# Scan stage of a two-layer network: decay factors in SBUF, state sums divided anew among the engines

**Profiler page.** One profiled execution on the slowest core, in us unless ns is written; L12 is line 12 of the kernel. 1 busy time (PEld: TensorE's weight loads), 2 busy tenths in 40 slices (PEclk: granted clock), 3 DMA queues, 4 the chain that ended last, 5 costly groups with the idle time before them and its releaser, 6 DMA issues.

```text
span 614.5 us, 9389 instructions; the slowest of 8 cores (606.4 to 614.5 us)
## 1 busy us (share of the span) xinstructions
PE 504.1 (82%) x3736; PEld 328.4 (53%) x3736; DVE 427.4 (70%) x701; ACT 286.4 (47%) x363; POOL 296.7 (48%) x212
## 2 busy tenths in 40 slices
PE   2999798999899998979989576556666665889997
PEld 2857665555557775654434254344444444575486
DVE  4267397989796235578576899999999999363011
ACT  1223023344336767645543655665566655445300
POOL 1000414999994001001004799999999998203000
PEclk9989599999899999998995858999888888899999
DMA  8964775200000000000001110010110000000001
GB/s 219 231 221 137 227 193 168 61 4 1 4 1 4 2 2 3 1 2 0 3 0 50 54 70 35 35 69 34 35 68 35 35 35 0 1 2 0 0 22 47
DMA packets 19889, 32.45 MB, mean 53 GB/s; under 512 B 4259, under 2 KB 12963, under 8 KB 19843
## 3 DMA queue, kind: packets, MB, share of 16 engines
q1 hardware_dynamic: 18614, 30.73, 16.9%
q10 hardware_dynamic: 1232, 1.12, 0.5%
HBM read 24.25 MB, written 1.21 MB: 41 GB/s over the span
## 4 chain that ended last, share of the span: by engine, by line
PE 52%; DVE 29%; issue 11%; ACT 3%; DMA 3%; SPq 2%; DVEq 0%; ACTq 0%
DVE arena L1344 8%; DVE arena L1332 6%; DVE slots L1180 6%; PE PS L1592 5%; PE PS L1548 5%; PE PS L1849 4%; PE PS L1839 4%; PE PS L1561 4%; PE PS L1455 3%; PE PS L1799 3%; PE PS L1405 3%; PE PS L1824 2%; DVE cos L1344 2%; PE PS L1777 2%; DMA arena<-in_WqT 2%
## 5 line engine op out<-in xcount | busy, mean ns | idle before, releaser
L752 POOL TENSOR_TENSOR arena<-arena 128x1024 f32<-128x1024 f32 x64 | 149.8, 2369 | 53.9 <-DMA arena<-b_d 48.3
L1799 PE MATMUL PS<-ident,arena 128*128 128x128 f32 x448 | 78.8, 308 | 67.1 <-DVE arena L1332 58.1
L1344 DVE TENSOR_TENSOR_SCAN arena<-PS,arena 128x1024 f32<-128x1024 f32 x56 | 127.1, 2276 | 3.1 <-ACT PS L958 3.1
L1799 PEld LDWEIGHTS PS<-ident,arena 128*128 128x128 f32 x448 | 58.3, 158 | 104.4 <-DVE arena L1332 44.8
L931 ACT ACTIVATE arena<-PS 128x1024 f32<-128x1024 f32 x72 | 73.6, 1024 | 71.0 <-PE PS L1561 54.3
L1180 DVE TENSOR_REDUCE slots<-PS 128x1 f32<-128x512 f32 (+3 forms) x152 | 93.0, 657 | 19.4 <-PE PS L1551 17.6
L958 ACT ACTIVATE PS<-arena,a_neg 128x1024 f32<-128x1024 f32 x64 | 71.4, 1115 | 8.9 <-DVE arena L1344 7.5
L1548 PE MATMUL PS<-arena 96*128 96x512 bf16 (+3 forms) x192 | 58.9, 344 | 7.8 <-DMA arena<-arena 2.9
L1561 PE MATMUL PS<-arena 99*128 99x128 bf16 x576 | 55.9, 221 | 0.0
L1592 PE MATMUL PS<-arena 128*32 128x128 f32 x1152 | 51.7, 282 | 0.0
L1332 DVE SCALAR_TENSOR_TENSOR arena<-PS,c_t,arena 128x512 f32<-128x512 f32 x64 | 46.4, 725 | 3.8 <-PE PS L1799 3.8
(11 more groups left out here) (228 smaller groups left out, 924.3 us busy)
## 6 DMA issues: line engine op xcount, KB each, us to landing
arena<-b_d SPq DMA_DIRECT2D x16, 512.0 KB, 3.3
arena<-arena SPq DMA_DIRECT2D x22, 192.0 KB
arena<-arena SPq DMA_DIRECT2D x22, 64.0 KB
z_first<-in_x SPq DMA_DIRECT2D x2, 512.0 KB, 6.9
arena<-in_WqT SPq DMA_DIRECT2D x1, 1024.0 KB, 12.1
arena<-in_WkT SPq DMA_DIRECT2D x1, 1024.0 KB, 15.5
w_in<-in_WvT SPq DMA_DIRECT2D x1, 1024.0 KB, 18.2
X<-in_L_ffn_W_expT SPq DMA_DIRECT2D x1, 1024.0 KB, 10.4
```

Source lines behind the costliest of these rows:

```text
L752: u_ready.step(pool.tensor_tensor(u_r[n % URING], dtx[:, d], bb[(s + 1) % 2], ALU.mult))
L1344: h_ready.step(V.tensor_tensor_scan(h_r[n % HRING], a_psum[n % 2], u_r[n % URING], 0.0, ALU.mult, ALU.add))
L1799: last = tr(PS[:, TURN_BANKS[n % len(TURN_BANKS)], d * P:(d + 1) * P], h_r[(s * DTL + d) % HRING][:, i * P:(i + 1) * P], ident[:, :])
```

**Old kernel.**

| | before |
|---|---|
| median time | 615.83 us |
| profiled execution, its time | 616.29 us |
| its span, slowest core (all cores 606.4 to 614.5) | 614.5 us |
| granted TensorE clock, means of the cores | 0.919 to 0.938 |
| VectorE busy | 427.4 us (70%) |
| GpSimd busy | 296.7 us (48%) |
| ScalarE busy | 286.4 us (47%) |
| TensorE matmul busy | 504.1 us (82%) |
| scans, L1344 (56 with outputs in the arena) | 127.1 us, 2276 ns each |
| ScalarE decays, L958, x64 | 71.4 us, 1115 ns each |
| ScalarE scaling, L945, x32 and x32 | 21.9 and 22.0 us, 686 ns each |

**Reference program.**

```python
dt = jax.nn.softplus(dt_r @ W_dt.T + b_dt)
a_diag = -jnp.exp(A_log)

def step(h, inp):
    dt_t, b_t, c_t, x_t = inp
    a_bar = jnp.exp(dt_t[:, :, None] * a_diag)
    h = a_bar * h + (dt_t * x_t)[:, :, None] * b_t[:, None, :]
    y = jnp.einsum('bds,bs->bd', h, c_t) + D * x_t
    return (h, y)
```

**Change tried.** The decays are written to SBUF (two places of 1024 columns: a tensor of its own and two rows of z_first) instead of PSUM. The freed PSUM banks hold sums: TensorE now sums the tiles 1, 2, 3, 5 and 6, GpSimd adds tile 7, VectorE adds 0 and 4, and ScalarE scales six tiles of eight. Turned tiles go through three banks instead of two, and TensorE's sums stand three tiles behind the turning. The first exponential no longer waits for the read of the D products. Some banks of other stages are moved to match.

```diff
--- before.py
+++ after.py
@@ -99,9 +99,10 @@
     J_PE = J - 6
 
 
-    HRING, URING, ABANKS, OUT_BANKS = 8, 4, (4, 6), (4, 5)
-    TURN_BANKS, SUM_BANKS = (0, 1), (2, 3)
-    ADDED, SUMMED, POOLED, BEHIND = (0, 2, 4, 6), (1, 5), (3, 7), DTL + 1
+    HRING, URING, OUT_BANKS = 8, 4, (4, 5)
+    TURN_BANKS, SUM_BANKS, YG_BANKS = (0, 1, 7), (4, 5, 6, 2, 3), (7, 0)
+    ADDED, SUMMED, POOLED, BEHIND = (0, 4), (1, 2, 3, 5, 6), (7,), DTL + 1
+    SCALED = (1, 2, 3, 5, 6, 7)
 
     Z_BANKS, Z_PLACE, Z_STEP = ((2, 3), (0, 1)), 90, 4
     XR = R + 2 * S
...
@@ -206,6 +207,7 @@
         n_pieces = sb("n_pieces", [HG * NT, PIECES, P], BF16)
         recip = sb("recip", [P, 2, NT])
         c_t = sb("c_t", [P, NT, S])
+        decay_tile = sb("decay_tile", [P, T])
         path_half = sb("path_half", [P, T // 2])
 
         z_first = sb("z_first", [P, 5, DI])
@@ -296,7 +298,7 @@
         y_s = part(at + 2 * DTL * T, NT * DI).rearrange("p (i d) -> p i d", i=NT)
         at += 3 * DTL * T
         u_r = [part(at + i * T, T) for i in range(URING)]
-        a_psum = [PS[:, b:b + 2, :].rearrange("p a n -> p (a n)") for b in ABANKS]
+        decays = [decay_tile[:, :], z_first[:, 2:4, :].rearrange("p i d -> p (i d)")]
 
         x_rows = dtx[0:XR, 3]
 
...
@@ -471,6 +473,14 @@
         def at_step(st):
 
             return RATE * (st - FRONT_STEP)
+
+        def scaled_tile(s, i):
+
+            return scaled_t[(s * len(SCALED) + SCALED.index(i)) % len(scaled_t)]
+
+        def turned_state(s, i):
+
+            return whole(TURN_BANKS[(s * NT + i) % len(TURN_BANKS)])
 
         def own_step(engine, eng, ins):
 
@@ -727,18 +737,16 @@
             advance(due([steps(h) for h in range(NH)]), DONE - 1)
 
 
-            def add_scaled(m):
-
-                s, i = m // DTL, 2 * (m % DTL) + 1
-                if i in POOLED:
-                    j = POOLED.index(i)
-                    pool.wait_ge(y_scaled.sem, y_scaled.at(m + 1))
+            def add_scaled(s):
+
+                for i in POOLED:
+                    pool.wait_ge(y_scaled.sem, y_scaled.at(s * len(SCALED) + SCALED.index(i) + 1))
                     if s:
-                        done = (s - 1) * len(POOLED) + j + 1
+                        done = (s - 1) * len(POOLED) + POOLED.index(i) + 1
                         pool.wait_ge(y_pooled.sem, y_pooled.at(done))
                     else:
                         pool.wait_ge(d_read[i // TH].sem, d_read[i // TH].at(i % TH + 1))
-                    y_pooled.step(pool.tensor_tensor(y_s[:, i], y_s[:, i], scaled_t[m % DTL], ALU.add))
+                    y_pooled.step(pool.tensor_tensor(y_s[:, i], y_s[:, i], scaled_tile(s, i), ALU.add))
 
             for s in range(S):
                 pool.wait_ge(bb_in[s % 2].sem, bb_in[s % 2].at(s // 2 + 1))
@@ -750,10 +758,10 @@
                     if n >= URING:
                         pool.wait_ge(h_ready.sem, h_ready.at(n - URING + 1))
                     u_ready.step(pool.tensor_tensor(u_r[n % URING], dtx[:, d], bb[(s + 1) % 2], ALU.mult))
-                    if n >= 2 * DTL:
-                        add_scaled(n - 2 * DTL)
-            for m in range((S - 2) * DTL, S * DTL):
-                add_scaled(m)
+                if s >= 2:
+                    add_scaled(s - 2)
+            for s in range(S - 2, S):
+                add_scaled(s)
 
 
             for h in range(NH):
@@ -936,13 +944,21 @@
 
             def scale_states(m):
 
-                s, i = m // DTL, 2 * (m % DTL) + 1
+                s, j = divmod(m, len(SCALED))
+                i = SCALED[j]
                 wait(h_T, s * NT + i + 1)
-                if s and i in SUMMED:
-                    wait(y_summed, (s - 1) * len(SUMMED) + SUMMED.index(i) + 1)
-                elif s:
-                    wait(y_pooled, (s - 1) * len(POOLED) + POOLED.index(i) + 1)
-                y_scaled.step(A(scaled_t[m % DTL], whole(TURN_BANKS[i % 2]), ACT.Copy, scale=c_t[:, i, s:s + 1]))
+                if m >= len(scaled_t):
+                    sb, jb = divmod(m - len(scaled_t), len(SCALED))
+                    ib = SCALED[jb]
+                    if ib in SUMMED:
+                        wait(y_summed, sb * len(SUMMED) + SUMMED.index(ib) + 1)
+                    else:
+                        wait(y_pooled, sb * len(POOLED) + POOLED.index(ib) + 1)
+                y_scaled.step(A(scaled_t[m % len(scaled_t)], turned_state(s, i), ACT.Copy, scale=c_t[:, i, s:s + 1]))
+
+            def scaled_by(n):
+
+                return max(0, n - BEHIND + 1) * len(SCALED) // DTL
 
 
             act.wait_ge(ev("a_exp"), 2)
@@ -954,13 +970,12 @@
                     if s == 0:
                         for h in range(NH):
                             wait(dt_ready[h], d + 1)
-                            wait(d_read[h], TH)
-                    a_ready.step(A(a_psum[n % 2], dt_t[:, d], ACT.Exp, scale=a_neg[:, s:s + 1]))
+                    a_ready.step(A(decays[n % 2], dt_t[:, d], ACT.Exp, scale=a_neg[:, s:s + 1]))
                     if s == 0:
                         keep_z(TH + d)
-                    if n >= BEHIND:
-                        scale_states(n - BEHIND)
-            for m in range(S * DTL - BEHIND, S * DTL):
+                    for m in range(scaled_by(n - 1), scaled_by(n)):
+                        scale_states(m)
+            for m in range(scaled_by(S * DTL - 1), S * len(SCALED)):
                 scale_states(m)
             act.wait_ge(a_ready.sem, a_ready.at(S * DTL))
             act.wait_ge(z_kept.sem, z_kept.at(NT))
...
@@ -1329,7 +1344,7 @@
                 wait(h_T, s * NT + i + 1)
                 if s:
                     wait(y_added, n - len(ADDED) + 1)
-                y_added.step(V.scalar_tensor_tensor(out=y_s[:, i], in0=whole(TURN_BANKS[i % 2]),
+                y_added.step(V.scalar_tensor_tensor(out=y_s[:, i], in0=turned_state(s, i),
                                                     scalar=c_t[:, i, s:s + 1], in1=y_s[:, i],
                                                     op0=ALU.mult, op1=ALU.add))
 
@@ -1341,20 +1356,17 @@
                     if n >= HRING:
                         wait(h_T, ((n - HRING) // DTL + 1) * NT)
 
-                    h_ready.step(V.tensor_tensor_scan(h_r[n % HRING], a_psum[n % 2], u_r[n % URING], 0.0,
+                    h_ready.step(V.tensor_tensor_scan(h_r[n % HRING], decays[n % 2], u_r[n % URING], 0.0,
                                                       ALU.mult, ALU.add))
                     if s:
                         for i in ADDED:
-                            if i * DTL // NT == d:
+                            if i // DTL == d:
                                 add_y(s - 1, i)
 
 
-            AHEAD = len(ADDED) - 1
-            for i in ADDED[:AHEAD]:
+            for i in ADDED:
                 add_y(S - 1, i)
             for i in range(NT + 2):
-                if i + AHEAD < len(ADDED):
-                    add_y(S - 1, ADDED[i + AHEAD])
                 if i < NT:
                     wait(z_ready, i + 1)
                     if i in SUMMED:
@@ -1773,34 +1785,43 @@
                 bank = SUM_BANKS[SUMMED.index(i)]
                 if s == 0:
                     mm(whole(bank), ident[:, :], y_s[:, i], start=True, stop=False)
-                wait(y_scaled, s * DTL + i // 2 + 1)
-                y_summed.step(mm(whole(bank), ident[:, :], scaled_t[i // 2], start=False, stop=(s == S - 1)))
+                wait(y_scaled, s * len(SCALED) + SCALED.index(i) + 1)
+                y_summed.step(mm(whole(bank), ident[:, :], scaled_tile(s, i), start=False, stop=(s == S - 1)))
 
             def turned_used(n):
 
                 s, i = divmod(n, NT)
-                if i % 2:
-                    wait(y_scaled, s * DTL + i // 2 + 1)
+                if i in SCALED:
+                    wait(y_scaled, s * len(SCALED) + SCALED.index(i) + 1)
                 else:
-                    wait(y_added, s * len(ADDED) + i // 2 + 1)
-
-
+                    wait(y_added, s * len(ADDED) + ADDED.index(i) + 1)
+
+
+            def sum_behind(n):
+
+                s, i = divmod(n, NT)
+                if n >= 0 and i in SUMMED:
+                    sum_states(s, i)
+
+            BACK = len(TURN_BANKS)
             for s in range(S):
+                for i in range(max(0, NT - BACK), NT if s else 0):
+                    sum_behind((s - 1) * NT + i)
                 wait(h_ready, (s + 1) * DTL)
                 for i in range(NT):
                     n = s * NT + i
-                    if s and i in SUMMED:
-                        sum_states(s - 1, i)
                     if n == 0:
                         wait(z_kept, NT)
-                    if n >= len(TURN_BANKS):
-                        turned_used(n - len(TURN_BANKS))
+                    if n >= BACK:
+                        turned_used(n - BACK)
                     for d in range(DTL):
-                        last = tr(PS[:, TURN_BANKS[n % len(TURN_BANKS)], d * P:(d + 1) * P],
```

(15 more changed lines are left out.)

**Forecast.** VectorE's scans and GpSimd's work were taken to take turns: 141 + 140 + 18 us make the scan stage 299 us, up 119 from 180; 615.8 plus 119, less 2.5, plus some 3 gives 735 us, range 714 to 755.

**After the run.** New time over old: 1.1735, so slower.

The changed kernel takes 725.76 us (median of 4 runs, 724.4 to 726.8). The ratio to the kernel before is 1.1735, 95% interval 1.1677 to 1.1792: 17% slower. Runs in the slower state, in which the cores of one die show a lower granted clock, are left out of all ratios and ranges here. The profiled execution took 725.14 us, with a span of 723.3 us beside 614.5 us before.

What follows compares the result with a forecast made beforehand.

Steps and rivals of the forecast that it cites:

- The main cause: Scan stage: with both scan inputs in SBUF, VectorE's scans and GpSimd's work take turns; the stage grows by 119 us.
- The sign: Whole kernel: slower by over 2%, given a chance of 0.87.
- the size of the stage: Scan stage: grows from 180 to 299 us, from 141 us of scans, 140 of products and 18 of pooled additions.
- A pair of scan and product: Scan stage: the two take turns, 64 scans at 2.2 us and 60 GpSimd products at 2.34 us.
- four products: Before the first scan: GpSimd makes four of its 64 products ahead, leaving 60 at 2.34 us in the stage.
- The gain at the head of the stage: In front of the first scan: the first exponential no longer waits for the D products, freeing about 2.5 us.
- the 3 us set aside behind the stage and for handovers: Some 3 us added for handovers and for TensorE coming out of the scan stage at a lower clock.
- TensorE's clock in the stage: Scan stage: TensorE idles more and leaves the stage at a lower clock, part of some 3 us added.
- The rival way: Scan stage: the scan does not exclude GpSimd, about 20 us less, 596 us in all; faster by over 2% had 0.11.
- The three extra sums and two extra scalings per state: Scan stage: TensorE gets three more sums per state and ScalarE two more scalings; both have room.

**Why the forecast came true, and where its terms were off.**

The change was forecast at 735 us, within 714 to 755, and measured 725.8 us, 17% slower than before.

The main cause was named right. The change moved the decays from PSUM to SBUF, so the scan on VectorE has both inputs in SBUF, and then it and GpSimd's products, which read SBUF, take turns instead of overlapping. With this alone put into the kernel before, the time was 741.7 us, 1.191 times that of before; with the whole change except that the scan reads PSUM, it was 603.6 us, 0.968 times. Each such scan makes one operation of GpSimd 2.0 us longer (a product that waits for a scan takes 4.33 us, one that doesn't 2.35 us), 64 scans cost about 125 us, and the stage of the scans went from 179.6 to 289.5 us. The sign could be read beforehand from one row: a product on VectorE with two SBUF inputs took 2.40 us when issued during a GpSimd product and 0.69 us otherwise. That the scan behaves like that product no row showed then. The Trainium skill, "SBUF — State Buffer", section "Who interferes with whom", says that a VectorE instruction with two SBUF inputs contends with a GpSimd instruction that reads SBUF, "not with one that only writes it". The traces agree: with GpSimd's products replaced by fills the scans took 2.26 us beside them, and the kernel 609.2 us.

The step that missed is the size of the stage: 299 us forecast, 289.5 us measured. A pair of scan and product was put at 2.20 + 2.34 = 4.54 us, as if each excluded the other over its whole interval. Measured, a product that waits for a scan takes 4.33 us, and the next operation starts 4.30 us after it did: some 0.2 us of each pair still overlap, 13 us over 64 pairs. Against it stands a smaller miss: four products were taken as made ahead of the first scan, as in the kernel before. On the slowest core, the one profiled, it was two:

```profile
338.32 0.68 DVE L1256 TENSOR_TENSOR arena<-PS,d_all 128x512 f32<-128x512 f32 x1
339.05 3.72 DVE L1359 TENSOR_TENSOR_SCAN arena<-decay_tile,arena 128x1024 f32<-128x1024 f32 x1
340.58 4.33 POOL L760 TENSOR_TENSOR arena<-arena 128x1024 f32<-128x1024 f32 x1
```

When the first scan was issued the second product was still running, and the third, started at 340.6 us, was caught by the scan and ended at 344.9 us. Two products of 2.35 us, 4.7 us, so came back into the stage. 299 - 13 + 5 is 291 us; 1.5 us stay open. This miss hangs on the core: GpSimd's first product, which waits for a transfer, started 4.0 us ahead of the first scan there, against 12.1 us in the kernel before. On five of the eight cores of the same execution it started 9.3 to 9.6 us ahead, four products were started in time, and the stage took 285.4 us, close to the forecast less the 0.2 us of each pair.

The gain at the head of the stage, put at 2.5 us because the first exponential no longer waits for the D products, is there: VectorE sat idle for 2.55 us between the last D product and the first scan before, 0.05 us after. Of the 3 us set aside behind the stage and for handovers about half was needed: the rest of the kernel after the last scan took 94.8 us, and 93.2 us before. TensorE's clock in the stage was lower, as forecast (0.79 of full, 0.87 before), but in the 11.5 us behind the last scan it was 0.99 again (1.00 before), so TensorE hardly came out of the stage slower. Its clock in the stage did not set the time, as GpSimd was busy for 287.5 of 289.5 us.

The rival way, that the scan might not exclude GpSimd, was priced at 596 us, from 20 us less in the stage. The changed kernel with its scan reading PSUM took 603.6 us, 0.968 of the kernel before as timed beside it; 0.968 of 615.8 us is 596 us. That the two agree so closely is partly luck. The stage itself shrank by 15.7 us, to 163.9 us, with VectorE busy for 160.1 us of it, and the interval of the ratio (0.959 to 0.977) allows 591 to 601 us. The rest of the change is thus a real gain of 3.2%, 15.7 us of it in the stage, where VectorE has 30 additions less, but only while the scan keeps one input in PSUM. The three extra sums and two extra scalings per state fit on TensorE and ScalarE, as forecast: with the scan reading PSUM they were busy for 136.0 and 125.5 of 163.9 us.

**What to carry to other kernels.**

Before moving an operand of a busy VectorE instruction from PSUM to SBUF, count its SBUF inputs and look at what GpSimd does in the same stretch. Here, with two SBUF inputs beside a GpSimd that reads SBUF, the times of the two engines nearly added up (4.3 us for a scan and a product) instead of overlapping. In a profile the mark is that the same instructions take longer on both engines at once, each by up to the other's time, while those with a PSUM input keep theirs (0.72 us here). A busy share near 100% on such an engine, as GpSimd's 287.5 of 289.5 us, then contains waiting, and is not all work. A GpSimd that only wrote left such scans alone (2.26 us beside fills).

**What the runs showed of the hardware that was not expected.**

The exclusion costs GpSimd 2.0 us per scan of 2.2 us, whichever of its operations is caught: the loss is the same for the product (4.33 against 2.35 us) and for the shorter addition (3.24 against 1.26 us).

TensorE's granted clock in this stage differed widely between the kernels, though VectorE or GpSimd set its pace. The scan stage of the kernel before with the decays in SBUF, then of the changed kernel with the scan reading PSUM (stretch, us, busy us of PE, PEld, DVE, ACT, POOL, granted TensorE clock, DMA share, GB/s):

```profile
346.00:647.00 301.00, 160.62 (x551) 104.40 (x549) 259.40 (x124) 113.41 (x127) 298.56 (x89) 0.61 0.07 25
```

```profile
344.00:509.00 165.00, 137.13 (x655) 81.61 (x655) 160.12 (x95) 125.84 (x158) 159.20 (x76) 0.99 0.13 46
```

With TensorE busy for 161 of 301 us the mean clock was 0.61 of full speed, so it was at the lower of the two levels (1.2 and 2.4 GHz) for most of the stage; with 137 of 165 us busy it was 0.99. In the kernel before it was 0.87 with 113 of 179.6 us, and in the changed kernel 0.79 with 181 of 289.5 us. In the first case the stage shows no cost of the clock, since GpSimd was busy for 298.6 of the 301 us; no run changed the clock alone.
